# Adding half of the attention result to the token tiles inside the last head's loop

**Trace summary.** The page is one execution under the profiler, slowest core; times in us unless marked ns, Lnnn a source line. Parts: engine busy times, 40 slices in busy tenths (PEclk is TensorE's granted clock), DMA queues, the critical chain, the costliest instruction groups (busy, mean ns, idle before and its releaser), DMA issues.

```text
span 1375.2 us, 30564 instructions
## 1 busy us (share of the span) xinstructions
PE 1227.1 (89%) x10777; PEld 719.1 (52%) x10778; DVE 864.9 (63%) x1767; ACT 613.4 (45%) x1054; POOL 233.7 (17%) x280
## 2 busy tenths in 40 slices
PE   5999899999999999967799999999965997959997
PEld 2447566666666666645344445444534765424443
DVE  5995454655555555578935554554357777778886
ACT  3444444544445534425144444444523343246664
POOL 2221000000000000000023233333258700110000
PEclk9997999999999999986899999999986787989999
DMA  5121353444534345314047767876345710000000
GB/s 198 62 84 49 146 193 131 184 148 176 188 138 185 129 179 190 153 46 184 4 153 245 264 239 266 293 248 199 101 140 121 110 24 3 1 1 16 23 23 27
DMA packets 43278, 180.98 MB, mean 132 GB/s; under 512 B 9173, under 2 KB 10513, under 8 KB 35409
## 3 DMA queue, kind: packets, MB, share of 16 engines
q0 software_dynamic: 19744, 95.41, 21.1%
q1 hardware_dynamic: 20016, 72.15, 14.8%
q10 hardware_dynamic: 3456, 12.58, 2.6%
HBM read 132.39 MB, written 47.73 MB: 131 GB/s over the span
## 4 chain that ended last, share of the span: by engine, by line
PE 51%; DVE 27%; issue 13%; ACT 4%; DVEq 2%; POOL 2%; DMA 1%; ACTq 0%; SPq 0%; POOLq 0%
PE ps L935 13%; PE ps L937 13%; PE ps L936 13%; DVE rs L1610 2%; PE ps L1049 2%; DVE ff L2044 2%; DVE amf L2051 2%; PE ps L1028 1%; PE ps L1123 1%; DVE we_sp L1404 1%; PE ps L1375 1%; PE ps L1357 1%; DVE bst L1477 1%; ACT vp L682 1%; PE ps L1274 1%
## 5 line engine op out<-in xcount | busy, mean ns | idle before, releaser
L935 PE MATMUL ps<-nT_hi,wa_hi 128*128 128x368 f16 x576 | 188.0, 326 | 11.9 <-DVE wa_lo L1404 7.7
L936 PE MATMUL ps<-nT_lo,wa_hi 128*128 128x368 f16 x576 | 187.5, 326 | 0.0
L937 PE MATMUL ps<-nT_hi,wa_lo 128*128 128x368 f16 x576 | 187.1, 325 | 0.0
L1771 DVE SCALAR_TENSOR_TENSOR nrm<-ps,xg,nrm 128x256 f32<-128x256 f32 x61 | 29.5, 484 | 122.0 <-ACT nrm L749 99.9
L523 POOL DMA_INDIRECT xg<-xrow,idx x61 | 61.3, 1005 | 263.3 <-PE ps L1123 116.8
L935 PE MATMUL ps<-wide,xT 128*128 x244 | 92.8, 380 | 12.6 <-issue 7.1
L1604 DVE SCALAR_TENSOR_TENSOR a<-sq,eps_row,E 128x184 f32<-128x184 f32 x32 | 13.1, 410 | 131.3 <-ACT sq L699 131.3
L936 PE MATMUL ps<-wide,xT 128*128 x244 | 92.5, 379 | 0.0
L937 PE MATMUL ps<-wide,xT 128*128 x244 | 92.5, 379 | 0.0
L1578 DVE SCALAR_TENSOR_TENSOR wide<-ps,wide 128x368 f32<-128x368 f32 x128 | 66.9, 538 | 39.5 <-PE ps L937 39.5
L1357 PE MATMUL ps<-qw,qT 128*128 128x512 bf16 x384 | 88.8, 386 | 2.6 <-DVE ff L2044 2.6
(11 more groups left out here) (317 smaller groups left out, 2894.7 us busy)
## 6 DMA issues: line engine op xcount, KB each, us to landing
we_st<-in_we POOLq DMA_DIRECT2D x16, 1536.0 KB, 6.8
wsp<-we_sp POOLq DMA_DIRECT2D x16, 1536.0 KB, 5.4
wide<-wsp SPq DMA_DIRECT2D x16, 1536.0 KB, 7.5
yslot<-yt POOLq DMA_DIRECT2D x61, 256.0 KB, 4.3
wq_st<-in_ffq SPq DMA_DIRECT2D x24, 512.0 KB, 4.5
wq_st<-in_ffq ACTq DMA_DIRECT2D x24, 512.0 KB, 4.0
wide<-in_wa SPq DMA_DIRECT2D x10, 1024.0 KB, 6.8
xt<-in_x SPq DMA_DIRECT2D x12, 512.0 KB, 3.5
```

The costliest lines, as they stand in the source:

```text
L935: nc.tensor.matmul(dst, lhs[0], rhs[0], start=start, stop=False)
L936: nc.tensor.matmul(dst, lhs[0], rhs[1], start=False, stop=False)
L937: return nc.tensor.matmul(dst, lhs[1], rhs[0], start=False, stop=stop)
L1771: V.scalar_tensor_tensor(ht, ps[:, 2 + p, FI:2 * FI], AS / WS if x is None else xgw[:, x, ds(D + e, 1)], sgt[:, p, :], ALU.mult, ALU.mult) ...
```

**Old kernel.**

| what | value |
|---|---|
| time, median of 3 runs | 1383.63 us (1383.22 to 1384.03) |
| profiled execution, its own time | 1377.17 us |
| span of its profile | 1375.2 us |
| TensorE busy | 1227.1 us (89%) |
| VectorE busy | 864.9 us (63%) |
| accumulation of one block, L1578 | 128 times, mean 538 ns |
| TensorE busy, 548 to 578 us | 29.44 of 30 us, granted clock 1.00 |
| TensorE busy, 578 to 606 us | 22.02 of 28 us, granted clock 0.88 |
| VectorE busy, 606 to 622 us | 15.72 of 16 us |

**Computes.**

```python
h = tok(x)                               # [64, 23, 512]
# power attention: 8 heads, 2 query rows of 128 each, causal in 23 tokens
a = where(causal, (q @ k.T * scale) ** 2 * exp(gate), 0)
y = (a @ v) / (sum(a) + 1e-6)
h = h + (y.reshape(B, T, 2048) @ Wc + bc)
# its statistics feed the next block
n = (h - mean(h)) / sqrt(var(h) + 1e-5)
h = h + ffn(n)                           # sigmoid router, top 4 of 16 experts, and a shared one
```

**Change tried.** Tiles 0 to 5 lie wholly in the first three chunks. In the last head, the chunks 1, 2 and 3 each turn two of them behind the weighted values (`c_turn` into banks 6 and 7), and VectorE adds them right behind `yT_lo` and takes their statistics later in the chunk. Tiles 6 to 11 stay where all 12 were. In the last head all three expert pieces of chunks 1 and 3 come behind `yT_lo` and the two additions, ahead of the two statistics. `out_proj` of the last head waits for the additions where they hold its banks. For this VectorE's last head is written out behind a loop of seven; TensorE's was so before.

```diff
--- before.py
+++ after.py
@@ -38,6 +38,8 @@
 FF = 2048
 NF = FF // 512
 EARLY = 8
+
+SUMMED = 2 * (CH - 1)
 
 GT = 3
 UNITS = HEADS + 1 + 1
@@ -986,6 +988,12 @@
                      after={0: tok_shift, NT + 1: lambda: gate_logits(0, 5), NT + 2: lambda: gate_logits(5, 10),
                             NT + 3: lambda: gate_logits(10, 13)})
             gate_logits(13, T // AT).then_inc(g_mm, 1)
+            def c_turn(k, bank):
+                pe.wait_ge(c_h, free(k))
+                for b in range(KD):
+                    ins = nc.tensor.transpose(ps[:, bank, b * P:(b + 1) * P], big[:, b, k * P:(k + 1) * P], ident[:])
+                ins.then_inc(c_tr, 1)
+
             def out_proj(g, c, blks=range(4)):
 
                 pe.wait_ge(b_lo, 2 * g + 4)
@@ -1033,6 +1041,8 @@
                     else:
                         if c == 1:
                             pe.wait_ge(wb_lo, i + 1)
+                        if last and c > 1:
+                            pe.wait_ge(c_h, ready(2 * c - 3))
                         out_proj(g - 1, c - 1, (0, 1))
                     pe.wait_ge(b_a, 2 * g + 1)
                     nc.tensor.matmul(ps[:, 3, REP * AT:2 * REP * AT], B["blk"][:], B["a"][:].rearrange("p r x -> p (r x)"),
@@ -1050,6 +1060,10 @@
                                                    B["v1"][w, a, :], B["a"][w, :, a * SL:(a + 1) * SL], start=True, stop=True)
                     ins.then_inc(b_av, 1)
 
+                    if last and c:
+                        pe.wait_ge(b_acc, 4 * g + 2)
+                        for k in (2 * c - 2, 2 * c - 1):
+                            c_turn(k, 6 + k % 2)
                     if 0 < c < CH - 1:
                         head_project(g + 1, c + 1, 0)
                     elif c == CH - 1 and not last:
@@ -1057,6 +1071,8 @@
                         head_project(g + 1, 0, 0)
                 if not last:
                     head_project(g + 1, 0, 1)
+                else:
+                    pe.wait_ge(c_h, ready(SUMMED - 1))
                 out_proj(g, c)
 
             pe.wait_ge(wa_lo, 1)
@@ -1082,15 +1098,9 @@
                                  [gw[x][:, b, HEADS:] for x in range(2)], b == 0, b == KD - 1)
                 ins.then_inc(r_mm, 1)
 
-            def c_turn(k, p, half):
-                pe.wait_ge(c_h, free(k))
-                for b in range(KD):
-                    ins = nc.tensor.transpose(ps[:, 2 + p, b * P:(b + 1) * P], big[:, b, k * P:(k + 1) * P], ident[:])
-                ins.then_inc(c_tr, 1)
-
             pe.wait_ge(b_acc, 4 * CH * HEADS + 2)
-            for k in range(NT):
-                c_turn(k, k % 2, k // 2)
+            for k in range(SUMMED, NT):
+                c_turn(k, 2 + k % 2)
             def row_turn(k, p, half):
                 pe.wait_ge(xs, ready(k))
                 pe.wait_ge(ln_lo, NT + k - 1)
@@ -1584,8 +1594,17 @@
                 cols = slice(x * 1024, (x + 1) * 1024)
                 split_lo(B["we_sp"][:, EW + x * 1024:EW + (x + 1) * 1024], B["we_st"][:, cols], B["we_sp"][:, cols], es_lo)
 
-            with dve.Fori(0, HEADS) as i:
-                order.enter(i, 1 + CH * 2 + 1)
+            def c_add(k, bank):
+                dve.wait_ge(c_tr, ready(k))
+                V.tensor_tensor(row(k), ps[:, bank, :], row(k), ALU.add).then_inc(c_h, 1)
+
+            def c_stats(k):
+                dve.wait_ge(c_h, k + 3)
+                dve.sem_inc(passed, 1)
+                tile_stats(k, k % 2, k // 2)
+
+            def head(i, last):
+
                 order(V.tensor_copy(B["LGh"][:], B["LG"][:, ds(i, 1), :].rearrange("p a b -> p (a b)")))
                 for c in range(CH):
                     g = CH * i + c
@@ -1615,19 +1634,31 @@
                         unit_a_lo(i + 1)
                     if c:
                         accumulate(g - 1, c - 1, (2, 3))
-                    if c % 2:
-                        expert_lo(2 * i + c // 2, 0)
-                        expert_lo(2 * i + c // 2, 1)
+                    if c % 2 and not last:
+                        for x in range(2):
+                            expert_lo(2 * i + c // 2, x)
                     for x in range(2):
                         dve.wait_ge(b_hi, 2 * g + x + 1)
                         V.tensor_tensor(windows(B["yT_lo"], x), weighted(x), windows(B["yT_hi"], x), ALU.subtract).then_inc(b_lo, 1)
+                    if last and c:
+                        c_add(2 * c - 2, 6)
+                        c_add(2 * c - 1, 7)
                     if c % 2:
-                        expert_lo(2 * i + c // 2, 2)
+                        for x in range(0 if last else 2, 3):
+                            expert_lo(2 * i + c // 2, x)
+                    if last and c:
+                        c_stats(2 * c - 2)
+                        c_stats(2 * c - 1)
                 dve.wait_ge(q_abs, 3 * i + 4)
                 order(V.tensor_tensor(asum[:], asum[:], apart[:], ALU.add))
                 dve.sem_inc(q_sum, 1)
                 accumulate(g, c)
-                order.leave(HEADS)
+
+            with dve.Fori(0, HEADS - 1) as i:
+                order.enter(i, 1 + CH * 2 + 1)
+                head(i, False)
+                order.leave(HEADS - 1)
+            head(HEADS - 1, True)
             unit_b_lo(HEADS)
 
             dve.wait_ge(q_tot, 1)
@@ -1635,20 +1666,11 @@
             order(V.reciprocal(wsc[:], wdq[:]))
             order(V.tensor_copy(wsc8[:], wsc[:].unsqueeze(2).broadcast_to([P, 3, 8])))
 
-            def c_add(k, p, half):
-                dve.wait_ge(c_tr, ready(k))
-                V.tensor_tensor(row(k), ps[:, 2 + p, :], row(k), ALU.add).then_inc(c_h, 1)
-
-            def c_stats(k, p, half):
-                dve.wait_ge(c_h, k + 3)
-                dve.sem_inc(passed, 1)
-                tile_stats(k, p, half)
-
-            for k in range(NT + 1):
+            for k in range(SUMMED, NT + 1):
                 if k < NT:
-                    c_add(k, k % 2, k // 2)
-                if k:
-                    c_stats(k - 1, (k - 1) % 2, (k - 1) // 2)
+                    c_add(k, 2 + k % 2)
+                if k > SUMMED:
+                    c_stats(k - 1)
                 if k == EARLY:
                     deviations(1, 0, EARLY, rc_ask)
                 if k == NT - 1:
```

**Estimate beforehand.** VectorE was taken to set the pace behind the last head: 7.1 us off there, 3.6 us back inside the head, so -3.5 us, or -2.0 with half clock. Likeliest was -2.9 us, giving 1380.7 us, range 1378.6 to 1382.8.

**Effect.** The edit hardly moved the run time (-0.3%).

The changed kernel takes 1379.15 us (median of 10 runs, 1377.17 to 1382.5) where the kernel before took 1383.66 us beside it (10 runs, 1379.83 to 1385.95). The ratio is 0.997, with a 95% interval of 0.996 to 0.998: 4.5 us less by the medians, 2.8 to 5.5 us by the interval.

What follows compares the result with a forecast made beforehand.

Steps and rivals of the forecast that it cites:

- Six tiles fewer behind the head take 7.1 us off.: Behind the last head, where VectorE sets the pace: six tiles fewer to add take about 7.1 us off the path.
- TensorE pays for the turns in chunks 1 and 2, 2.2 us.: Last head, chunks 1 and 2: TensorE is full and turning two tiles costs 1.09 us, so chunk 3 starts 2.2 us late.
- the rival of about 2 us of stalls in each of these chunks: Chunks 1 and 2: additions and statistics delay VectorE's gates and accumulations, TensorE stalls 2 us each, 1385 us; no separate chance given.
- In chunk 3 the third block of the last projection waits for VectorE.: Last projection: its third block's accumulation follows expert pieces (3.5 us) and statistics (1.3 us); remaining additions start 3.6 us late.
- TensorE's idle time ahead of the third block may bring the half clock and cost 1.5 us more, so that the likeliest gain is 2.9 us and not 3.5.: Last projection: 3.6 us idle before block three may halve TensorE's clock, about 1.5 us more; gain 2.0 to 3.5, likeliest 2.9.

**Why the time came out near the prediction, and which step failed.**

The main cause of the measured 4.5 us (2.8 to 5.5 by the interval) is that six of twelve token tiles no longer stand in the stage behind the last head, where VectorE is the limit. From the first addition there to the first row split it was 17.49 us before and is 10.46 us after, 7.03 us less. Inside the head 3.59 us come back. The stretch that holds the change, from the copy of the last head's gates on VectorE to the first split of a row behind the tiles, shrank from 79.07 to 75.63 us. With the tiles moved and the experts' pieces left in their old order the kernel kept the gain (ratio 0.9983, interval 0.9966 to 0.9999).

- *Six tiles fewer behind the head take 7.1 us off.* Right: 7.03 us. The additions there stood 1.19 us apart, VectorE's pace for an addition (0.67 us) and statistics (0.68 us) that overlap a little. With four tiles moved instead of six it was 12.83 us from the first addition to the row split.
- *TensorE pays for the turns in chunks 1 and 2, 2.2 us.* Right: counted from the copy of the last head's gates, the reciprocal of chunk 3 starts at 45.32 us before and at 47.24 us after, 1.9 us later. A pair of tiles took 1.09 us at full clock, and VectorE's gates and accumulations did not hold TensorE up; the rival of about 2 us of stalls in each of these chunks did not happen.
- *In chunk 3 the third block of the last projection waits for VectorE.* Right in what is waited for: an accumulation behind three experts' pieces (3.49 us) and two statistics (1.28 us). The block started 60.18 us after the copy of the gates (60.1 forecast), and the copy of the next weights came 3.59 us late where 3.6 was forecast (3.5 by the forecast's own times, 608.1 and 604.61). The closeness is in part luck: the turns cost 0.3 us less than forecast, and VectorE lost 0.47 us waiting for the third pair's turns, which was not forecast. The idle time itself was 1.49 us and not 3.6, mostly because the first two blocks ran at half clock and took 3.9 us. With the last expert's pieces left out this wait was gone, the stretch was 1.58 us shorter, and one run took 1376.29 us.
- *TensorE's idle time ahead of the third block may bring the half clock and cost 1.5 us more, so that the likeliest gain is 2.9 us and not 3.5.* This step failed. In the trace of the changed kernel the 12 matmuls of the first two blocks stood at half clock (0.51 us each, granted clock 0.50 from 599.2 to 604.4 us) and the 12 behind the wait at full clock (0.32 us). VectorE was busy with its queue until 606.65 us, so the slow matmuls cost nothing. What the half clock did cost was in the turns of the third pair, 1.97 us instead of 1.09, which made the additions wait 0.31 and 0.16 us. The term of 1.5 us measured about 0.5.

The forecast also took the kernel before from one trace, in which 9 slow matmuls are already paid for. There the four blocks follow each other, so each slow one counts, and with only VectorE's last head written out, the same work in the same order, there were 17, and the stretch was 80.27 us instead of 79.07. Against that the change would gain 80.27 - 75.63 = 4.6 us, so the two traces allow 3.4 to 4.6 us, beside 4.5 measured. That the term explains the distance between the forecast of 1380.7 us and the measured 1379.15 is not shown: a gain of 2.9 us still lies inside the interval.

Nor was the fear groundless. Four traces have such a wait ahead of the third block. Behind waits of 0.59 us (four tiles moved), 0.86 us (only the pieces reordered) and 1.49 us (the whole change) the clock was full. In a second execution with only the pieces reordered all 12 matmuls behind a wait of 1.38 us stood at half clock, and from the block's start to the copy of the weights it was 1.8 us longer. How often this happens to the changed kernel is open.

In two executions of the kernel that only reorders the experts' pieces, 8 and 17 of the last 24 matmuls stood at half clock. The Trainium skill, "TensorE: Matmul & The Clock Gate", Part 1, says that the number of matmuls that run cold, that is at half clock, varies from run to run of one kernel. These two traces agree.

What the diff puts beside the tiles, the experts' pieces behind the low halves, is not a cause. With it alone the ratio was 1.0015 (1.0001 to 1.003) and, measured again, 1.0003 (0.9993 to 1.0013). Writing out VectorE's last head alone gave 0.9997 (0.9984 to 1.001). With the tiles alone the kernel took 1379.56 us, ratio 0.9983, and its stretch was 74.94 us, 0.69 us shorter than with both, one trace each. The low halves let the projection start sooner, but its third block needs an accumulation from the same queue, and the pieces stand ahead of that instead.

Nor is the gain spread evenly over the tiles. With tiles 0 to 3 alone in the head the stretch was 74.95 us and the time 1379.08 us: the third pair costs 3.05 us in the last chunk, where VectorE is full, and saves 2.37 us behind it. The times, 1379.08 and 1379.15 us, do not tell the two apart. Four tiles with the pieces in their old order was not tried.

Why the two spans are equal (1375.2 and 1375.1 us) while the medians differ: the stretch starts 1.2 us later in the changed kernel's trace, where one earlier head took 59.25 us instead of 57.93, and the stages behind it took 1375.1 - 622.69 = 752.4 us against 750.2. In the eight traces of kernels with the same code there they took 750.2 to 757.0 us. The executions profiled ran 1377.17 us before, below all of its ten timed runs, and 1377.23 us after.

**What to carry to other kernels.**

Moving work out of a stage that one engine limits pays what that engine spent there, less what the new place charges; price each place by the queue that the next engine waits on, here tile pair by tile pair, since in the traces the last pair cost 3.05 us and gave 2.37. Reordering a queue in favour of one consumer gains little if that consumer needs something else from the same queue a few us later. When TensorE comes out of an idle gap at a lower clock, ask for both kernels whether the slow matmuls lie on the path: here the 12 with a wait for VectorE behind them cost nothing, and the 8 more without one cost 1.1 us. For changes of a few us, compare traces over a stretch between two fixed instructions and times over many runs, never single spans.

**What the runs showed of the hardware.**

- After a wait of 5.07 to 5.08 us TensorE came back at half clock, and stayed there for 9 matmuls (to about 602.1 us, from 599.21) in one execution and 17 (601.40 to about 606.6 us) in another, of the same work. After a wait of 2.80 us it came back at full clock in both traces of the reordered kernel and fell to half 0.6 and 1.1 us later. After a wait of 2.85 us, with four tiles moved, it came back at half clock. So of these three nearly equal waits two ended at full clock and one at half.
- Eight fp32 transposes of 128x128 took 1.09 us at full clock (567.11) and 1.97 us at half clock (599.14), so an instruction put into an idle gap can cost nearly double. At the same place they took 1.82 us with the pieces in their old order and 1.52 us with the last pieces left out.
- A head of the loop takes 57.9 us (57.84 to 57.94); in three of eight traces one of them took 59.23 or 59.25 us.
